# Attention step: projections of v placed ahead of the scores

## The diff under test

In TensorE's stream of a step the two calls that project v for the next chunk stand before the two calls that compute the scores, instead of after them. No instruction is added or taken away, and the streams of the other engines are as they were. The second run of 64-row matmuls becomes `attend_state(1)`, `state_gain(0)`, `attend(1)`; six matmuls of 512 columns on all 128 rows follow, and then the scores.

```diff
                             state_gain(0, c, par, j)
                             if tail:
                                 attend(1, c - 1, nxt, (j - 1) % CPB)
-                            score(0, c, par)
-                            score(1, c, par)
                             if front:
                                 project("v0", c, nxt)
                                 project("v1", c, nxt)
+                            score(0, c, par)
+                            score(1, c, par)
                             if last:
                                 routing_T(c, par)
                             if live(c, 2):
```

## The computation

```python
q = _heads(x @ wq.T); k = _heads(x @ wk.T); v = _heads(x @ wv.T)
phi_q = _phi(q, omega); phi_k = _phi(k, omega)      # exp(proj - norm) / sqrt(M)
kv_cumsum = jnp.cumsum(jnp.einsum('bhnm,bhnd->bhnmd', phi_k, v), axis=2)
k_cumsum = jnp.cumsum(phi_k, axis=2)
out = jnp.einsum('bhnm,bhnmd->bhnd', phi_q, kv_cumsum)
z = 1.0 / (jnp.einsum('bhnm,bhnm->bhn', phi_q, k_cumsum) + 1e-06)
out = (out * z[..., None]).transpose(0, 2, 1, 3).reshape(b, n, H * D)
return out @ wo.T + bo
...
x = x + gb * ffn(h)       # top-2 routing into 8 experts of capacity 1024
```

## The kernel as it stood

| what | value |
|---|---|
| time without the profiler, median of 3 | 730.0 us (729.62 to 730.08) |
| the profiled execution's own time (its span) | 811.6 us |
| PE busy in the span | 744.8 us (92%) |
| DVE busy | 538.3 us (66%) |
| ACT busy | 382.7 us (47%) |
| POOL busy | 335.7 us (41%) |
| PE idle before the matmuls of line 348 | 30.0 us, of it 28.8 on "issue" |

### One profiled run, no edit

One profiled execution on the slowest core, in us unless ns is written; L12 is line 12 of the kernel. 1 busy time (PEld: TensorE's weight loads), 2 busy tenths in 40 slices (PEclk: granted clock), 3 DMA queues, 4 the chain that ended last, 5 costly groups with the idle time before them and its releaser, 6 DMA issues. The chain is left out here.

```text
span 811.6 us, 27349 instructions
## 1 busy us (share of the span) xinstructions
PE 744.8 (92%) x11452; PEld 637.3 (79%) x11452; DVE 538.3 (66%) x1685; ACT 382.7 (47%) x740; POOL 335.7 (41%) x625
## 2 busy tenths in 40 slices
PE   8999899999999999999999999999999889999957
PEld 8788778777777777887777888878777678989943
DVE  6678667667666676766666777677666635556425
ACT  5656444444444455544444555455444124344310
POOL 3114443444444444444444444444433622555650
PEclk9999999999999999999999999999999999999979
DMA  9871000000000000000000000000000044435218
GB/s 270 340 282 55 13 8 7 12 9 13 8 10 9 9 9 9 9 9 9 9 9 9 9 9 9 9 9 10 9 8 10 16 120 138 152 118 154 79 50 302
DMA packets 32705, 47.25 MB, mean 58 GB/s; under 512 B 4132, under 2 KB 20168, under 8 KB 32584
## 3 DMA queue, kind: packets, MB, share of 16 engines
q1 hardware_dynamic: 23296, 32.62, 12.2%
q0 software_dynamic: 4096, 8.42, 3.2%
q10 hardware_dynamic: 5192, 4.47, 1.7%
HBM read 22.21 MB, written 23.36 MB: 56 GB/s over the span
## 5 line engine op out<-in xcount | busy, mean ns | idle before, releaser
L648 ACT COPY v_sb<-bank 128x512 f32<-128x512 f32 x64 | 37.6, 587 | 181.2 <-PE bank L279 179.4
L348 PE MATMUL bank<-v_sb,scores 64*64 64x65 f32 x2048 | 69.5, 224 | 30.0 <-issue 28.8
L1297 POOL DMA_INDIRECT y_rows<-y_sb,row_id x64 | 63.5, 993 | 68.3 <-DVE y_sb L1442 51.2
L1038 POOL TENSOR_TENSOR h_lo<-h_full,h_hi 128x192 fp32r<-128x192 f32 x32 | 19.0, 594 | 168.3 <-ACT h_hi L641 168.3
L348 PEld LDWEIGHTS bank<-v_sb,scores 64*64 64x64 f32 x2048 | 51.2, 133 | 42.3 <-issue 42.2
L768 DVE SCALAR_TENSOR_TENSOR expo_q<-norm_q,bank 128x512 f32<-128x512 f32 x64 | 43.9, 688 | 50.4 <-PE bank L279 49.4
L1108 POOL DMA_INDIRECT dispatched<-h_cur,slot x64 | 67.2, 1050 | 17.8 <-issue 16.1
L1376 ACT ACTIVATE hidden<-bank,b_col 128x512 f32<-128x512 f32 x64 | 41.4, 687 | 59.9 <-PE bank L1348 38.2
L632 ACT ACTIVATE phi_k<-expo_k 128x1024 f32<-128x1024 f32 x32 | 33.9, 1058 | 74.1 <-DVE expo_k L768 71.5
L893 DVE SCALAR_TENSOR_TENSOR mid<-bank,state 128x260 f32<-128x260 f32 x56 | 24.0, 428 | 62.9 <-remote 48.6
L527 PEld LDWEIGHTS bank<-woT,attT 128*128 128x128 f32 x512 | 61.9, 191 | 3.1 <-ACT attT L738 0.6
(11 more groups left out here) (243 smaller groups left out, 2101.8 us busy)
## 6 DMA issues: line engine op xcount, KB each, us to landing
dispatched<-blank SPq DMA_DIRECT2D x16, 524.0 KB, 3.0
region<-dispatched SPq DMA_DIRECT2D x30, 262.0 KB
y_rows<-blank SPq DMA_DIRECT2D x8, 512.0 KB, 4.0
w_nat<-in_L_ffn_w_dram SPq DMA_DIRECT2D x8, 256.0 KB
y_got<-y_rows SPq DMA_DIRECT2D x8, 256.0 KB, 6.9
y_got<-y_rows ACTq DMA_DIRECT2D x8, 256.0 KB, 7.8
out_dram<-x_sb SPq DMA_DIRECT2D x8, 256.0 KB, 3.8
w_sb<-in_L_ffn_w_dram ACTq DMA_DIRECT2D x6, 256.0 KB
```

The source lines that it names most:

```text
L348: mm = pe.matmul(out(i, z, side), scores[keys, (2 * g + z) * 4 + i, :], v_sb[par][keys, 8 * z + 4 * g + i, :], start=(j == 0 and side == 0 ...
L1297: pool.indirect_dma_start(out=y_rows[:, :], out_offset=bass.IndirectOffsetOnAxis(ap=row_id[par][:, t:t + 1].bitcast(U32), axis=0), in_=y_s ...
```

## On the chip

The kernel needs nearly the same time, 0.38% less.

The change made the kernel a little faster: 727.07 us (726.45 to 727.74, 5 executions) against 729.88 us (729.18 to 730.08), a ratio of 0.9962 with a 95% interval of 0.9949 to 0.9975. The forecast was 733 us, slower.

The account below looks back on a forecast made before the run. The prediction took TensorE to bound the attention steps, with the profiled stalls and clock drops, and so the gain, mostly absent from the measured time. It added 3 us for extra passages to 730, giving 733 us, range 721 to 739.

Parts of the forecast that it names:

- the stalls and the clock drops of the first profile: Second run of 64-row matmuls: idle 34 us in 500, clock 0.94 costing about 30; taken as mostly absent from measured time.
- The sum: Whole kernel: 730 us plus 3 us for the added passages into 64-row work, giving 733 us.
- The subtraction of two totals: Profiled span 811.6 less time 730.0 is 81.6 us; idle time and clock drops, about 70 us, use up nearly all.
- the stated range: Forecast range for the whole kernel's time, 721 to 739 us.
- One more passage from 128-row into 64-row work: In each of 31 attention steps, TensorE idles 0.1 us more at the added passage, 3 us in all.
- The masking of the scores and the other work of VectorE, begun later: Attention steps: 1.28 us masking starts later, about 0.2 us to spare; exponents and expert choice move up to 0.5 us; nothing added.
- The strongest way to the other side: Attention steps: clock drops unprofiled too, full rows keep it up, saving about half a microsecond a step, 715 us; faster 0.32.

## Review

### Why the prediction was wrong

**The main cause.** The change took out stalls in which TensorE had run out of instructions, and paid for it with a longer step. The instructions come in packets of 16 KB, 256 at a time, and the engine can go on 2.2 us or more after a packet has begun. In the kernel before, the second run of 64-row matmuls went through some 280 instructions in 2.2 us, so a packet that began early in that run came too late, and the engine stood still for up to 1.2 us: together with four in the shorter first run, eleven stalls, 7.9 us of idle time between 60 and 540 us. Each of them ends a whole multiple of 256 instructions after the others. In the kernel after, six 512-column matmuls that need 12 instructions in 1.4 us stand in the middle, and one stall of 0.8 us is left. The step without a stall grew from 16.49 to 16.76 us. Over 29 steps of attention that is +7.8 us for the step and about -11 us for the stalls: 488.3 us became 485.1, which is the measured gain of 2.8 us (727.07 against 729.88).

**The step that failed.** The prediction took both the stalls and the clock drops of the first profile (span 811.6 us) to be mostly absent from the measured time of 730 us, and so the gain as well. The drops are indeed absent (granted clock 1.00 from 100 to 540 us when the kernel before was profiled again, with a span of 728.6 us; 0.94 from 100 to 600 in the first profile), and so are the regular gaps of 0.4 us. But a different kind of stall is in the measured time, rarer and longer, worth some 10 us of the 488. The sum had no term for it. The subtraction of two totals (811.6 - 730.0 = 81.6 us against an estimate of 70) could not see a rest of that size. That 727.07 us lies within the stated range is luck: the one term of the sum was too small, and a larger one of the other sign was missing.

**The term that was mis-sized.** One more passage from 128-row into 64-row work was put at 0.1 us; it costs 0.27 us a step, 7.8 us over 29 steps instead of the 3 us forecast. By itself this would have made the kernel slower still, about 738 us. With one unused transposition put ahead of the scores of the kernel before, and no other work in the cut, the kernel took 737.08 us against 731.28, which shows that a cut alone loses.

**What was right.** The masking of the scores and the other work of VectorE, begun later, hold TensorE up nowhere: it shows no wait on VectorE between 60 and 540 us. Nor was the clock the source of the gain, as it was 1.00 in both kernels. The strongest way to the other side that was named (the clock kept up, 715 us) didn't happen; the kernel became faster, but by another mechanism.

**How much is the change and how much its alignment.** With 128 instructions added in the opening, half a packet, and the attention steps untouched, the order of before lost nearly all its stalls: its 29 steps took 480.5 us. With the same number of added instructions in a cheaper form they took 479.3 us, and the whole kernel 726.28 us against 731.07, no slower than the kernel after. With the first form of the half packet the order after took 730.91 us against 730.16 for the order of before. With a whole packet added, the order of before stalled in the same six steps as without; with a half or a quarter (64 instructions), in others. So the gain of 2.8 us belongs to the pair of order and alignment: the order after is nearly free of stalls in its three traces (one, none and none, at two different alignments), at a fixed price of 7.8 us, and the order of before has stalls that cost between 1 and 10 us by where the packets fall.

**Open.** Why the packets are asked for when they are was not settled; in the kernel before they begin between 107 and 285 instructions ahead of the boundary at which they are needed. Nor was it tried whether the scatter of the routed rows, whose transfers stand near the stall that was looked at, makes a packet later (stalls ended between 2.2 and 3.0 us after the packet's start); it was never taken away.

### What to carry to other kernels

Idle time on "issue" in a run of small matmuls, with the operands long there, is a reason to look at the instruction queue in the DMA view: a packet that starts inside the run, or just ahead of it, and 2.2 to 3.0 us before the engine goes on (its transfer is over by then) names the cause. The proof is to number the engine's instructions: all 61 such gaps here ended at multiples of 256 from each other. Long matmuls inside such a run protect it, but one more passage into 64-row work costs about 0.3 us each time, so put them where such a passage stands anyway. And before a gain below 1% is put down to a reordering, shift the instruction stream by half a packet and measure both orders again: here that alone moved the kernel by as much.

### What the runs showed that was not expected

- The first profile of the kernel before (811.6 us) was longer than the second (728.6 us) of the same program, with gaps of 0.4 us after each six or so 64-row matmuls, 28.8 us of them before line 348, and stretches at half the clock. Unlike the stalls above they don't lie 256 instructions apart. The timed executions of 730 us leave no room for this, and the second profile shows none of it; one such trace invites a theory about a thing that is not in the time. What brought it about stays open.
- Moving from 128-row into 64-row matmuls leaves 0.32 us between starts where 0.23 us is the rule among passes of v, and together with what follows costs 0.27 us a step. The Trainium skill, page "TensorEngine Tiling (Array Packing)", section "Key Properties", states that a change of tiling mode drains the engine; the trace agrees with it in the 0.09 us that are added between the starts.
- The block of instructions that stalls an engine can be read from the trace to the instruction: with TensorE's instructions numbered by 256, all 61 stalls of thirteen traces ended at the same remainder, 193. Adding 64 or 128 instructions ahead of the loop changed the steps that stall, and the remainder stayed.
- 128 useless instructions in the opening made the kernel 0.6% faster (726.28 against 731.07 us).
